# Attention on one core: the place of the second score of a step in TensorE's queue and in the ring of PSUM banks

## The chip, the core and the metric

The kernel runs on one core of a Trainium2 chip, in fp32. The time is the device time of one execution in microseconds (us). It computes two layers on a batch of 2 x 2048 tokens of width 512; the change touches only the attention of the second layer.

## What is computed

The first layer (a gated cumulative sum, an MLP with a layer norm) gives `x`. The second one normalises and modulates it, projects queries, keys and values, applies a rotation to the first head, and then, for 16 heads of width 32 and 2048 queries and keys:

```
scores = einsum("bqhd,bkhd->bhqk", qh, kh) / sqrt(hd)
scores = scores + bias[h, q, k]        # depends on k - q only, constant from a distance of 128
attn   = softmax(scores, axis=-1)
ctxv   = einsum("bhqk,bkhd->bqhd", attn, vh)
```

The output projection and an MLP follow. The exact softmax needs the maximum of each row of scores before any exponential of that row.

## The kernel before

The stages run one after another with a barrier between them: preparation, first layer, `project_qkv`, `attention`, `project_context`, `mlp`. Each engine's instruction stream is written by hand, and semaphores order the engines among each other.

`attention` works on 16 **pairs** of heads (`PAIRS`). A pair has 64 **steps** (`STEP`); step t is one tile of 128 keys by 512 queries for both heads of the pair. In a step TensorE computes two **scores**, `("score", t, 0)` and `("score", t, 1)` (128x512 each, `scores`, L1205). ScalarE takes the exponential of each from its bank (`probs<-ps`, L1305). GpSimd adds up exponentials for the denominators, one instruction over both heads for 40 of the 64 steps (L1426). After every second step TensorE multiplies older exponentials by the values (`product`, L1215); at some steps it also sums the added tiles (`total`, L1224). I call what lies between two products a **duo**: an even step and the odd one behind it.

In between, TensorE computes the row maxima's scores of the *next* pair. These are the **units**: 128 of them for each pair, 128 queries by 512 keys (`unit`, L1200), of which VectorE takes the maximum only (`mx`, L1342, or `trash`/`mx` with the bias added, L1337). In the last 8 steps the units belong to the pair after the next one. The finished maxima go through ScalarE and GpSimd (`m_hi`, `m_lo`, L1400) and by DMA into the rows of `q`; a pair's first score waits for that DMA (`m_in`).

A step is a **band step** when its tile touches the diagonal band where the bias varies (`segment(t)`); there VectorE first adds the bias into the score's bank (`add_band`, L1358), and only then does the exponential run. 22 of the 64 steps are band steps, and each has one unit (`COUNT`). The other 42 are plain, with two or three units, 20 and 22 of them. By duo, (units of the even step, units of the odd step), the pair runs: (1,3)(1,3)(1,2)(1,1)(1,1)(3,1)(2,1)(3,1)(2,1), seven times (3,2), (3,3), six times (2,3), (1,2)(1,3)(1,2)(1,3)(1,1)(1,1)(2,1)(3,1)(2,1).

`users(n, t)` lists scores and units of a step in one order. This list is the order of TensorE's queue and also hands out the banks: `bank` gives the i-th user of a pair bank (i mod 6), and before user i TensorE waits until user i-6 has been read (`bank_free`): its exponential for a score (`exp_done`), its maximum for a unit (`unit_max`). ScalarE takes the scores in order, VectorE the units and band additions in the order of the list. The two remaining banks hold products and sums. Before the change the order of a plain step is score 0, one unit, score 1, the other units; a band step, with its one unit, is score 0, score 1, unit.

Of the kernel before, what the change touches and what calls it, by code (L numbers as in the profile page):

```python
# [964 lines left out]
def attention(nc, g):  # L965
# [7 lines left out]
    with ctx:  # L973
# [104 lines left out]
        def users(n, t):  # L1078

            ahead = 1 if t < STEP - EARLY else 2  # L1080
            units = [("unit", ahead, FIRST[t] + i) for i in range(COUNT[t])]
            if isinstance(n, int) and n + ahead >= PAIRS:
                units = []
            between = min(max(len(units) - 1, 0), 1)
            return [("score", t, 0)] + units[:between] + [("score", t, 1)] + units[between:]

        def turns(n):

            return [(t, user) for t in range(STEP) for user in users(n, t)]
# [95 lines left out]
        def _(pe):  # L1185
# [42 lines left out]
            def pair(n, u):  # L1228
                begun = not isinstance(n, int) or n > 0
                pe.wait_ge(m_in, n * 128 + 128 + START)  # L1230
                i = 0
                for t in range(STEP):
                    for kind, x, y in users(n, t):
                        if kind == "unit" and y == 0:
                            pe.wait_ge(qk_in[(u + x) % SETS], (n + x) // SETS * 160 + 160 + START)
                        bank_free(n, i)
                        if kind == "score":
                            scores(n, u, x, y, bank(n, u, i))
                        else:
                            unit(n + x, (u + x) % SETS, y, bank(n, u, i))  # L1240
                        i += 1
                    if t == 1 and begun:
                        product(n - 1, (u - 1) % SETS, DUOS - 1)
                    if t % 2 == 1 and t >= 3:
                        product(n, u, (t - 3) // 2)
                    if t + STEP in SUM_AT and begun:
                        total(n - 1, *SUM_AT[t + STEP])
                    if t in SUM_AT:
                        total(n, *SUM_AT[t])
# [786 lines left out]
```

## Time and profile before

| | us |
|---|---|
| median of 3 runs (lowest, highest) | 3916.55 (3914.99, 3917.73) |
| the profiled execution | 3919.49 |
| its span, first to last instruction | 3917.7 |
| attention, opening units and pairs with units | about 1069 to 2881 |
| the last pair, without units | about 2881 to 3002 |

Read it like this: a duo is the time between the first score of an even step and that of the next even step. The pattern of a pair repeats from pair to pair, so one pair in the middle (the eighth, 1968.65 to 2085.20 us) stands for all.

### The profile page before, as it was taken

To read this page: it belongs to the slowest core of one execution; us is meant where nothing else is said; L and a number is where in the kernel's file an instruction comes from. 1 tells how busy PE (TensorE), PEld (TensorE's weight loads), DVE (VectorE), ACT (ScalarE), POOL (GpSimd) and SP (SyncE) were. 2 spreads that over 40 slices of the span, in tenths; PEclk is the share of its full clock that TensorE was granted. 3 is DMA by queue.
4 is the path that set the end of the run, shared out by engine and by line. 5 is a ranking of instruction groups with operands and counts; after the bars stand their busy time and mean duration, and the time that the engine had idled before them with its cause. 6 is when DMAs were issued, how large, how long until landed. Compare 5 with 4: busy or idle time off the path is not lost. (4 is left out here: it accounts for less than half of the span.)

```text
span 3917.7 us, 51244 instructions
## 1 busy us (share of the span) xinstructions
PE 3595.7 (92%) x17212; PEld 2249.3 (57%) x17212; DVE 2285.3 (58%) x4614; ACT 1463.0 (37%) x2602; POOL 2300.1 (59%) x1177
## 2 busy tenths in 40 slices
PE   6799998599699999999999999999985869999998
PEld 3677776477444444444444444444431758888787
DVE  3254645344498888888888888888851632222222
ACT  2111111222116566666666665656664021111111
POOL 1344443343218888888888888888886423333333
PEclk8899999799859999999999999999997989999999
DMA  6422231445630332123233213233002930000000
GB/s 240 137 98 95 68 125 43 158 177 192 185 77 8 68 66 63 40 44 69 63 66 69 50 30 66 63 69 66 12 18 62 333 116 33 32 32 32 32 32 33
DMA packets 188947, 319.52 MB, mean 82 GB/s; under 512 B 64371, under 2 KB 80915, under 8 KB 178839
## 3 DMA queue, kind: packets, MB, share of 16 engines
q1 hardware_dynamic: 180501, 310.88, 27.4%
q10 hardware_dynamic: 8256, 6.29, 0.7%
q8 instruction: 97, 1.59, 0.2%
q14 instruction: 93, 0.76, 0.1%
HBM read 219.18 MB, written 103.69 MB: 82 GB/s over the span
## 5 line engine op out<-in xcount | busy, mean ns | idle before, releaser
L1426 POOL TENSOR_TENSOR probs<-probs 128x1024 f32<-128x1024 f32 x640 | 1508.3, 2392 | 267.2 <-ACT probs L1305 265.5
L1305 ACT ACTIVATE probs<-ps 128x512 f32<-128x512 f32 x2048 | 1087.7, 601 | 707.7 <-DVE ps L1358 358.6
L1342 DVE TENSOR_REDUCE mx<-ps 128x1 f32<-128x512 f32 x1344 | 867.3, 684 | 129.2 <-PE ps L1200 127.0
L1200 PE MATMUL ps<-k,q 126*128 126x512 f32 x2048 | 823.8, 437 | 48.1 <-DMA v<-v_d 32.7
L1205 PE MATMUL ps<-q,k 128*128 128x512 f32 x2048 | 810.1, 430 | 37.9 <-DMA q<-m_lo 37.9
L1205 PEld LDWEIGHTS ps<-q,k 128*128 128x128 f32 x2048 | 373.8, 191 | 546.2 <-DVE mx L1342 157.6
L1215 PE MATMUL ps<-probs,v 128*32 128x512 f32 x4096 | 548.6, 608 | 3.8 <-ACT cx L1279 2.7
L1200 PEld LDWEIGHTS ps<-k,q 126*128 126x128 f32 x2048 | 403.4, 198 | 234.6 <-ACT probs L1305 88.7
L1337 DVE CUSTOM_DVE_ANT_0 trash<-ps,wide 128x512 f32<-128x512 f32 x704 | 471.2, 684 | 44.9 <-PE ps L1200 32.8
L1881 POOL TENSOR_TENSOR u_lo<-u,u_hi 128x512 fp32r<-128x512 f32 x128 | 175.8, 1375 | 447.6 <-DVE u_hi L1831 447.6
L1358 DVE TENSOR_TENSOR ps<-ps,wt 128x256 f32<-128x256 f32 (+2 forms) x704 | 278.3, 439 | 219.4 <-PE ps L1205 219.4
L1831 DVE CAST u_hi<-u 128x512 fp32r<-128x512 f32 x128 | 55.8, 440 | 509.8 <-ACT u L1776 509.8
L1776 ACT ACTIVATE u<-ps,b 128x512 f32<-128x512 f32 x128 | 88.3, 690 | 530.2 <-PE ps L59 514.5
L1224 PE MATMUL ps<-probs,ones 128*32 128x512 f32 x1536 | 202.1, 598 | 14.9 <-POOL probs L1426 14.9
L57 PE MATMUL ps<-h_hi,w_hi 128*128 128x512 f32 x512 | 201.2, 393 | 5.4 <-POOL h_lo L1876 4.9
L57 PE MATMUL ps<-w_hi,u_hi 128*128 128x512 f32 x512 | 200.6, 392 | 2.8 <-POOL u_lo L1881 2.8
L59 PE MATMUL ps<-h_hi,w_lo 128*128 128x512 f32 x512 | 200.2, 391 | 0.0
L58 PE MATMUL ps<-h_lo,w_hi 128*128 128x512 f32 x512 | 200.2, 391 | 0.0
L59 PE MATMUL ps<-w_hi,u_lo 128*128 128x512 f32 x512 | 199.3, 389 | 0.0
L58 PE MATMUL ps<-w_lo,u_hi 128*128 128x512 f32 x512 | 199.2, 389 | 0.0
L675 POOL TENSOR_TENSOR a_lo<-attn,a_hi 128x512 fp32r<-128x512 f32 x64 | 85.0, 1342 | 175.8 <-ACT a_hi L548 175.8
L1215 PEld LDWEIGHTS ps<-probs,v 128*32 128x32 f32 x4096 | 80.8, 108 | 173.0 <-ACT probs L1305 85.7
(211 smaller groups left out, 4735.6 us busy)
## 6 DMA issues: line engine op xcount, KB each, us to landing
rb<-ratio_d SPq DMA_DIRECT2D x128, 128.0 KB, 5.0
q<-q_hi_d SPq DMA_DIRECT2D x32, 512.0 KB, 9.1
k<-k_hi_d SPq DMA_DIRECT2D x32, 512.0 KB, 11.7
x<-x_d SPq DMA_DIRECT2D x16, 1024.0 KB, 5.5
xk<-in_x_t SPq DMA_DIRECT2D x8, 1024.0 KB, 11.4
xt<-in_x_chunks SPq DMA_DIRECT2D x8, 1024.0 KB, 7.4
y<-in_x_tiles SPq DMA_DIRECT2D x8, 1024.0 KB, 5.3
x_d<-z SPq DMA_DIRECT2D x8, 1024.0 KB, 4.3
```

Of the source, the lines that this page charges most:

```text
L57: pe.matmul(out, w_hi, x_hi, start=start, stop=False)
L58: pe.matmul(out, w_hi, x_lo, start=False, stop=False)
L59: return pe.matmul(out, w_lo, x_hi, start=False, stop=stop)
L1200: pe.matmul(out, q[0:MROW, u, a, qt * P:(qt + 1) * P], k[0:MROW, u, a, kc * CH:(kc + 1) * CH], start=True, stop=True).then_inc(unit_mm, 1)
L1205: pe.matmul(out, k[:, u, a, kt * P:(kt + 1) * P], q[:, u, a, qc * CH:(qc + 1) * CH], start=True, stop=True).then_inc(st_mm, 1)
L1215: mm = pe.matmul(av[HD * i:HD * i + HD, :], v[:, u, kd, HD * a:HD * a + HD], pe_ring[:, t % RING, a, :], start=kd == 0, stop=kd == QD - 1)
L1224: mm = pe.matmul(sums[HD * i:HD * i + HD, :], ones[:, :], half_sum(h, r, i // 2)[:, i % 2, :], start=r == 0, stop=r == ROUNDS - 1)
L1305: act.activation(pe_ring[:, t % RING, a, :], bank(n, u, at["score", t, a]), ACT.Exp).then_inc(exp_done, 1)
L1337: dve.tensor_tensor_reduce(out=trash[:, e % 2, :], in0=scores, in1=wide[:, u, a, at:at + CH], scale=1.0, scalar=-3.0e38, op0=ALU.add, op1= ...
L1342: dve.tensor_reduce(out, scores, AX.X, ALU.max).then_inc(unit_max, 1)
L1358: dve.tensor_tensor(near, near, wt[:, u, a, (lo - kt + 1) * P:(hi - kt + 2) * P], ALU.add).then_inc(band_added, 1)
L1426: pool.tensor_tensor(out, other, last, ALU.add).then_inc(added, 1)
```

## The change

In every step both scores now come first and all units behind them. That alters plain steps only: score 1 moves one place forward, and the first unit one place back, in TensorE's queue, in VectorE's list and in the ring of banks. Band steps are as before, and so is the last pair, which has no units. Numbers of instructions, data and semaphores are unchanged.

```diff
             units = [("unit", ahead, FIRST[t] + i) for i in range(COUNT[t])]
             if isinstance(n, int) and n + ahead >= PAIRS:
                 units = []
-            between = min(max(len(units) - 1, 0), 1)
-            return [("score", t, 0)] + units[:between] + [("score", t, 1)] + units[between:]
+            return [("score", t, 0), ("score", t, 1)] + units
```

## Rows read from the trace of the kernel before

**Rows 1.** The page: span, busy time of TensorE, granted clock in 40 slices.

```profile
span 3917.7 us, 51244 instructions
PE 3595.7 (92%) x17212; PEld 2249.3 (57%) x17212; DVE 2285.3 (58%) x4614; ACT 1463.0 (37%) x2602; POOL 2300.1 (59%) x1177
PEclk8899999799859999999999999999997989999999
```

**Rows 2.** Stretches: start:end, length, busy us (instructions) per engine, granted clock, DMA share, GB/s.

```profile
1968.65:2085.21 116.56, 113.33 (x609) 54.03 (x609) 96.61 (x220) 70.53 (x135) 99.48 (x46) 0.99 0.27 58
1968.65:1974.09 5.44, 5.43 (x25) 2.58 (x25) 3.46 (x8) 2.09 (x4) 2.96 (x2) 0.69 0.21 47
```

**Rows 3.** Timeline, TensorE's matmuls, a (3,2) duo: start, length, engine, line, operation.

```profile
2012.16 0.50 PE L1205 MATMUL ps<-q,k 128*128 128x512 f32 x1
2012.50 0.40 PE L1200 MATMUL ps<-k,q 126*128 126x512 f32 x1
...
2014.13 0.40 PE L1200 MATMUL ps<-k,q 126*128 126x512 f32 x1
2014.45 1.07 PE L1215 MATMUL ps<-probs,v 128*32 128x512 f32 x8
2015.45 0.50 PE L1205 MATMUL ps<-q,k 128*128 128x512 f32 x1
```

**Rows 4.** Timeline, TensorE's weight loads of the same duo.

```profile
2012.16 0.19 PEld L1205 LDWEIGHTS ps<-q,k 128*128 128x128 f32 x1 [0.84 <-DVE mx L1337]
2012.27 0.19 PEld L1200 LDWEIGHTS ps<-k,q 126*128 126x128 f32 x1
...
2013.91 0.19 PEld L1200 LDWEIGHTS ps<-k,q 126*128 126x128 f32 x1
```

**Rows 5.** Timeline, ScalarE and VectorE in the same duo.

```profile
2012.78 0.60 ACT L1305 ACTIVATE probs<-ps 128x512 f32<-128x512 f32 x1 [1.96 <-PE ps L1205]
2013.27 0.59 ACT L1305 ACTIVATE probs<-ps 128x512 f32<-128x512 f32 x1
2012.93 0.69 DVE L1342 TENSOR_REDUCE mx<-ps 128x1 f32<-128x512 f32 x1 [0.95 <-PE ps L1200]
```

**Rows 6.** Timeline, TensorE in an earlier (3,2) duo, one weight load held up.

```profile
2004.64 0.50 PE L1205 MATMUL ps<-q,k 128*128 128x512 f32 x1
2006.31 0.19 PEld L1205 LDWEIGHTS ps<-q,k 128*128 128x128 f32 x1 [0.19 <-DVE mx L1337]
2006.39 0.42 PE L1205 MATMUL ps<-q,k 128*128 128x512 f32 x1
2006.65 0.39 PE L1200 MATMUL ps<-k,q 126*128 126x512 f32 x1
2007.97 0.50 PE L1205 MATMUL ps<-q,k 128*128 128x512 f32 x1
```

**Rows 7.** Timeline, steps 14 to 17: VectorE's units and bands, the waits behind them.

```profile
1995.10 0.69 DVE L1337 CUSTOM_DVE_ANT_0 trash<-ps,wide 128x512 f32<-128x512 f32 x1 [0.16 <-issue]
1996.91 0.76 DVE L1358 TENSOR_TENSOR ps<-ps,wt 128x256 f32<-128x256 f32 x2
1998.08 0.19 PEld L1200 LDWEIGHTS ps<-k,q 126*128 126x128 f32 x1 [0.27 <-ACT probs L1305]
```

**Rows 8.** Timeline, the last weight load of the (3,3) duo.

```profile
2028.49 0.19 PEld L1200 LDWEIGHTS ps<-k,q 126*128 126x128 f32 x1 [0.31 <-DVE mx L1337]
```

**Rows 9.** Timeline, VectorE: the band additions of step 46.

```profile
2052.88 0.54 DVE L1358 TENSOR_TENSOR ps<-ps,wt 128x128 f32<-128x128 f32 x2
```

**Rows 10.** Timeline, the end of the pair: GpSimd from step 52 on, the next pair's start.

```profile
2065.90 9.43 POOL L1426 TENSOR_TENSOR probs<-probs 128x1024 f32<-128x1024 f32 x4 [1.97 <-ACT probs L1305]
...
2076.52 4.75 POOL L1426 TENSOR_TENSOR probs<-probs 128x1024 f32<-128x1024 f32 x2
2081.21 0.27 POOL L1400 TENSOR_TENSOR m_lo<-nt,m_hi 128x32 fp32r<-128x32 f32 x1
2085.20 1.22 PE L1205 MATMUL ps<-q,k 128*128 128x512 f32 x2 [2.08 <-DMA q<-m_lo]
```

## The prediction

> **What bounds the kernel now.** I read the page first. The clock's line stands at 9 through slices 13 to 30, where attention runs, and TensorE is busy for 92% of the span [rows 1]. Then one pair by its stretch: of 116.56 us TensorE is busy in 113.33, GpSimd in 99.48, VectorE in 96.61, ScalarE in 70.53, at a granted clock of 0.99, which is 2.4 GHz nearly throughout [rows 2]. A busy share alone doesn't make TensorE the bound, so I took a duo apart. In a (3,2) duo the first matmul starts at 2012.16, the second 0.34 later, the ninth at 2014.13: seven places in 1.63, or 0.233 a place. The product comes 0.32 behind the ninth, and the next duo 1.00 behind that, 3.29 in all [rows 3]. There is no gap in it: the middle of a pair runs at TensorE's own pace. What the ring of banks asks for is met there, but barely. The ninth matmul needs the bank of score 1 of the even step. That exponential ends at 2013.27 + 0.59 = 2013.86 [rows 5], and the weight load that carries the wait starts at 2013.91 [rows 4], 0.05 later, for a matmul at 2014.13.
>
> How late may a weight load be? After the product the first load is at 2012.16 and the second at 2012.27 [rows 4], and the second matmul starts 0.34 behind the first in place of 0.233 [rows 3]; so 0.11 of a load can't be hidden. A load that starts up to 0.11 ahead of its matmul's place costs nothing, a later one costs the difference. The earlier duo bears it out: a load at 2006.31, its matmul at 2006.39 and the next at 2006.65, so 0.26 for 0.233, and a duo of 3.33 for 3.29 [rows 6]. A hold-up of some 0.03 went through to the duo's end undiminished. I lean on that below.
>
> **The change part by part.** Nothing is added or removed; each altered step only swaps two places. I count from the duo's first matmul, places 0 to 8.
>
> *Score 1 from place 2 to place 1.* It is finished 0.23 sooner. ScalarE can't use that: the two exponentials start 0.49 apart (2012.78, 2013.27) although one lasts 0.60 [rows 5], so they are at ScalarE's pitch, and the score lies ready before its turn. Exponential of score 1: done 1.70 after the duo's start, before and after. Worth nothing, at most the 0.02 or so by which a backlogged ScalarE might start sooner.
>
> *First unit from place 1 to place 2.* VectorE was idle for 0.95 and started its maximum 0.43 behind the unit's matmul (2012.50, 2012.93) [rows 3, 5]. It will start 0.23 later, so will all of VectorE's work behind it. In a plain duo this is harmless: that maximum ends at 0.57 + 0.43 + 0.69 = 1.69.
>
> *The ring.* Place 6 waits for place 0, a score, as before. Place 7 waited for the unit at place 1, ready at 2012.93 + 0.69 = 2013.62, or 1.46. It now waits for score 1, ready at 1.70. Its load starts at 1.75 and its matmul at 1.86 at the earliest; its place is one ahead of the ninth's 1.97, so 1.74. **It comes 0.12 to 0.13 late**, and the product, and all of TensorE's queue, with it. Place 8 waited for 1.70 and now for 1.69 and stands at 1.86 + 0.23 = 2.09: no second hold-up. Queued behind the late matmul are the other unit and the product; they wait, nothing else passes them.
>
> The swap hurts so where a duo has eight places or more and starts with a plain step: seven (3,2), six (2,3), one (3,3), and the (3,1) duos at steps 10, 14 and 60. Duos of seven places have no place 7. In (1,2) and (1,3) duos the swap lies in the odd step, VectorE still works on the bands when its unit lands, and places 6 and 7 wait for the band step's scores as before: nothing.
>
> *What the end of a pair absorbs.* The next pair's first score waits for the maxima. TensorE was idle for 2.08 there, and the chain into it is GpSimd's: idle for 1.97 until the exponential of step 52, then 9.43, a scaling and 4.75 without a gap up to `m_lo` at 2081.21, then DMA [rows 10]. What is late before step 52 arrives in full at the next pair. What TensorE loses behind it, the (3,1) duo at step 60 among it, has up to 2.08 of cover and costs nothing; without that cover it would be 0.13 more.
>
> *Sum for a pair.* 16 duos before step 52 at 0.13: 2.08. Four of these (steps 20, 22, 40, 42) already have a hold-up like [rows 6] that the new one swallows: -0.09. The (3,3) duo has a tenth place, whose load at 2028.49 already waited for VectorE [rows 8]; VectorE is 0.23 later, so +0.11 over the 0.13. Steps 14 to 17: VectorE goes from a unit at 1995.10 through two more into the bands of step 15 at 1996.91 without idling, and their exponentials release the load at 1998.08 that waited for 0.27 [rows 7]. With VectorE 0.23 later this stretch can't hide it: I take +0.14, the rest being spent in waits that were there already. At step 46 the same handover occurs once more, the bands start at 2052.88 with no idle time ahead [rows 9]; VectorE is 0.23 later and TensorE 0.13, so +0.11. Together 2.08 - 0.09 + 0.11 + 0.14 + 0.11 = **2.35 us a pair**.
>
> Fifteen pairs carry units, the sixteenth none: 15 x 2.35 = 35 us. The profiled execution's 3919.49 (span 3917.7 and 1.8 around it) lies 2.9 above the median of 3916.55; I expect 3955 for a profiled one, and **3952** for the median, 0.9% slower.
>
> *Bounds.* Per duo, the late place costs no more than a whole place, 0.23: 16 x 0.23 x 15 = 55, and 3972. At the low end, the only hold-up of this kind that the trace shows costs 0.03 to 0.04 a duo [rows 6]; at 0.05 a duo, 12 us and 3928. I take 0.13, since each of its parts (1.70, 0.05, 0.11, 1.74) is read in the very duo.
>
> A rule of the Trainium skill speaks against that: TensorE: Matmul & The Clock Gate, section "Step-by-step: what each phase is for", says that weight loads are pulled ahead of matmuls in flight, so that the next tile's weights load while this one's matmul runs. By it the 0.22 between the load at 2013.91 and its matmul would be slack, and a load at 1.75 for a place at 1.74 might be hidden further than I allow. The second matmul's 0.34 behind its first says that 0.11 stays visible; the trace sides with me, on one kind of case.
>
> **The rivals.**
>
> *The ring absorbs it (same).* If ScalarE starts its second exponential sooner, or the load needs less than 0.11 at that place, 0.13 shrinks to 0.03 or less: 0.5 us a pair, 7 us, 3924. For it: only a few hundredths separate each of these times from the next. Against it: in [rows 6] 0.03 of delay came out as a duo 0.04 longer, so nothing behind the load takes it up. That the change does nothing, as plain duos would already be bound elsewhere, belongs here as well.
>
> *Faster.* ScalarE waits for scores after each product (1.96 in [rows 5]), and score 1 is ready 0.23 sooner. The wait is for score 0, though, whose place doesn't change. If the exponentials moved forward by 0.05 and the hold-ups of [rows 6] vanished with them, a pair would gain 0.09 at four duos and perhaps as much at bands: 3 us, 3914. More than 0.2% would need 0.52 a pair; no wait of that size hangs on score 1.
>
> *More than the ring: the clock.* Each pair's first duo runs at a mean granted clock of 0.69, so partly at 1.2 GHz, behind TensorE's wait for the maxima [rows 2, 10]. If the new hold-ups brought one further duo of each pair down to 1.2 GHz, each of nine places would cost at most a second 0.233, 2.1 us a pair: up to 31 on top, 3983. Against it: hold-ups of 0.27 and 0.31 stand in this pair [rows 7, 8] and its clock is 0.99 as a whole [rows 2]. The Trainium skill names such a mechanism: TensorE: Matmul & The Clock Gate, section "A second HAM failure mode: psum-queue depth-cycling", has the clock oscillate when TensorE idles briefly while it cycles through banks; this pair doesn't show it.
>
> *VectorE's delay runs on.* If its 0.23 isn't swallowed at steps 14 to 17 and 46 to 51 but stalls TensorE in full, 0.5 a pair more: 3960; this is inside my range.
>
> **How the numbers follow.** Forecast with its bounds 76%, same 12%, the clock 7%, faster 4%, a sum below its lower bound but still slower 1%. The range reaches from 3922, into the case of no change, to 3972, the upper bound; it leaves out half of the case of no change, the clock and faster, 17%. About 0.2% (7.8 us) is what a measurement of this kernel can tell from no change; so faster 0.04, same 0.12, slower 0.84.
>
> **What would show it.** After the change a (3,2) duo lasts 3.41 to 3.42 (3.29 before), with one weight load in it that waits for ScalarE's exponential, at the eighth place; the other places stay at 0.233. First maxima start 1.0 behind a duo's start in place of 0.77. The pair lasts 118.9, TensorE's wait for `m_in` at its end is about 2.0 still, and GpSimd's idle time before step 52's addition remains. Wrong would be the step on weight loads if the duo is 3.3, the step on the absorbing end if the pair grows by more than its duos before step 52, and the step on ScalarE's pitch if the second exponential starts less than 0.49 behind the first.

## The result and the profile after

The changed kernel takes 3949.09 us (median of 4 runs, 3947.1 to 3954.16) against 3916.11 (4 runs of the kernel before beside it): a ratio of 1.0086, 95% interval 1.0068 to 1.0103. It is 33 us slower; 3952 was forecast, in a range from 3922 to 3972.

The profiled execution took 3949.38 us. The code is one line shorter, so L1200, L1205, L1305, L1337, L1342 are now L1199, L1204, L1304, L1336, L1341.

The page, same lines as [rows 1]:

```profile
span 3947.6 us, 51244 instructions
PE 3622.4 (92%) x17212; PEld 2229.9 (56%) x17212; DVE 2282.5 (58%) x4614; ACT 1462.3 (37%) x2602; POOL 2300.8 (58%) x1177
PEclk8899999799869999999999999999998989999999
```

The same pair and its first duo by stretches, as in [rows 2]:

```profile
1979.90:2097.61 117.71, 114.66 (x609) 52.48 (x609) 96.43 (x220) 70.51 (x135) 99.52 (x46) 1.00 0.26 57
1979.90:1984.41 4.51, 4.46 (x24) 1.84 (x24) 3.23 (x8) 2.06 (x4) 3.15 (x2) 1.00 0.03 8
```

Nobody has more work: VectorE 96.43 for 96.61, ScalarE 70.51 for 70.53, GpSimd 99.52 for 99.48, and TensorE has 609 records as before. Its busy time is up all the same, 114.66 for 113.33: a matmul whose weight load waits shows as a longer matmul here, not as idle time. The pair is longer, 117.71 for 116.56, and its granted clock is 1.00 for 0.99, so the loss is waiting and not the clock. The first duo even got shorter, 4.51 for 5.44, at full clock; I come back to that.

The duo at step 24, TensorE's matmuls and, in the second fence, its weight loads (compare [rows 3, 4]):

```profile
2023.13 0.73 PE L1204 MATMUL ps<-q,k 128*128 128x512 f32 x2
2023.70 0.86 PE L1199 MATMUL ps<-k,q 126*128 126x512 f32 x3
2024.40 0.63 PE L1204 MATMUL ps<-q,k 128*128 128x512 f32 x2
2024.88 0.73 PE L1199 MATMUL ps<-k,q 126*128 126x512 f32 x2
2025.54 1.07 PE L1214 MATMUL ps<-probs,v 128*32 128x512 f32 x8
2026.54 0.50 PE L1204 MATMUL ps<-q,k 128*128 128x512 f32 x1
```

```profile
2023.12 0.30 PEld L1204 LDWEIGHTS ps<-q,k 128*128 128x128 f32 x2 [0.84 <-DVE mx L1336]
2023.47 0.66 PEld L1199 LDWEIGHTS ps<-k,q 126*128 126x128 f32 x3
2024.17 0.42 PEld L1204 LDWEIGHTS ps<-q,k 128*128 128x128 f32 x2
2024.88 0.30 PEld L1199 LDWEIGHTS ps<-k,q 126*128 126x128 f32 x2 [0.29 <-ACT probs L1304]
```

ScalarE and VectorE in it (compare [rows 5]; the first line holds both exponentials of step 24, the second is score 1's alone):

```profile
2023.74 1.09 ACT L1304 ACTIVATE probs<-ps 128x512 f32<-128x512 f32 x2 [2.04 <-PE ps L1204]
2024.24 0.59 ACT L1304 ACTIVATE probs<-ps 128x512 f32<-128x512 f32 x1
2024.13 0.69 DVE L1341 TENSOR_REDUCE mx<-ps 128x1 f32<-128x512 f32 x1 [1.03 <-PE ps L1199]
```

The eighth place (place 7, counted from 0) is the one with the wait. Score 1's exponential starts at 2024.24, still 0.50 behind score 0's, and ends at 2024.83, which is 1.70 after the duo's start, to the hundredth as before. The load waits for it and starts at 2024.88, 0.05 later; to keep its place (2024.87) it would have had to start by 2024.76. Its matmul is recorded at 2024.88 too, and the delay shows behind it: over the pairs the ninth matmul starts 2.09 after the duo's start (median; 1.97 before), so 0.33 behind the eighth in place of 0.233. The product moves with it. The duo lasts 3.41 for 3.29. VectorE's first maximum starts at 1.00 for 0.77.

Beside bands, steps 14 to 17 (compare [rows 7]), weight loads with a wait and the two band additions:

```profile
2005.79 0.19 PEld L1199 LDWEIGHTS ps<-k,q 126*128 126x128 f32 x1 [0.30 <-ACT probs L1304]
2006.77 0.19 PEld L1199 LDWEIGHTS ps<-k,q 126*128 126x128 f32 x1 [0.30 <-ACT probs L1304]
2009.25 0.30 PEld L1204 LDWEIGHTS ps<-q,k 128*128 128x128 f32 x2 [0.28 <-ACT probs L1304]
```

```profile
2005.78 0.69 DVE L1336 CUSTOM_DVE_ANT_0 trash<-ps,wide 128x512 f32<-128x512 f32 x1 [0.15 <-issue]
2006.39 1.28 DVE L1341 TENSOR_REDUCE mx<-ps 128x1 f32<-128x512 f32 x2
2007.59 0.76 DVE L1357 TENSOR_TENSOR ps<-ps,wt 128x256 f32<-128x256 f32 x2
```

Duo 14 is 0.49 longer (the load at 2005.79 waits for the exponential of band step 13, which is late because VectorE, set back by the swap in step 12, added that band later; the one at 2006.77 waits for score 1), and duo 16 is 0.24 shorter, because part of its own waits has been spent ahead of it.

The length of each duo, as the median over the 15 pairs with units, from the first matmul of its even step to that of the next:

| duos at steps | units | before | after | grows by |
|---|---|---|---|---|
| 18, 24, 26, 30 | (3,2) | 3.29 to 3.31 | 3.41 to 3.42 | 0.11 to 0.13 |
| 20 | (3,2) | 3.32 | 3.41 | 0.09 |
| 22, 28 (with a sum) | (3,2) | 4.19, 4.16 | 4.27, 4.27 | 0.08, 0.11 |
| 32 | (3,3) | 4.57 | 4.80 | 0.23 |
| 34, 38, 44 | (2,3) | 3.30 | 3.41 to 3.43 | 0.11 to 0.13 |
| 40 | (2,3) | 3.33 | 3.42 | 0.09 |
| 36, 42 (with a sum) | (2,3) | 4.15, 4.18 | 4.27 | 0.12, 0.09 |
| 10 | (3,1) | 3.91 | 4.04 | 0.13 |
| 14, 16 | (3,1), (2,1) | 3.09, 4.06 | 3.58, 3.82 | 0.49, -0.24 |
| 46 | (1,2) | 3.03 | 3.10 | 0.07 |
| 60 (behind step 52) | (3,1) | 3.94 | 4.28 | 0.34 |
| 62, up to the next pair's start | (2,1) | 5.03 | 4.70 | -0.33 |
| 2 to 8, 12, 48 to 58 | | | | 0.00, at most 0.01 |

The account over all pairs of the two profiled executions, spans 3917.7 and 3947.6, so 29.9: the duos from step 2 to 50 gave +31.7 (mean 91.24 for 89.14 a pair), the first duos -5.7 (4.84 for 5.22), the ends of the pairs (from step 52 on) +0.8, what lies ahead of the first pair and behind the fifteenth +3.1. The change hardly touches that last part, and over all twelve profiled executions of this document it lies anywhere between 2169.6 and 2182.1 us, so 3.1 says little. (In the profile before, the last unit ends at 2881, the time given above for the start of the last pair; its first score is at 2897.5.)

### The profile page after: what moved, and what is told of

The parts are those of the page before. It is cut to its first block and busy times, and to the rows that moved or that the text cites. A ratio compares the mean times of both kernels' runs of the same rounds, so it can differ in the third digit from the quotient of the medians.

```text
span 3947.6 us, 51244 instructions
## 1 busy us (share of the span) xinstructions
PE 3622.4 (92%) x17212; PEld 2229.9 (56%) x17212; DVE 2282.5 (58%) x4614; ACT 1462.3 (37%) x2602; POOL 2300.8 (58%) x1177
## 5 line engine op out<-in xcount | busy, mean ns | idle before, releaser
L1304 ACT ACTIVATE probs<-ps 128x512 f32<-128x512 f32 x2048 | 1087.0, 601 | 736.1 <-DVE ps L1357 377.6
L1341 DVE TENSOR_REDUCE mx<-ps 128x1 f32<-128x512 f32 x1344 | 868.5, 684 | 155.1 <-PE ps L1199 154.6
L1199 PE MATMUL ps<-k,q 126*128 126x512 f32 x2048 | 765.0, 447 | 49.9 <-DMA v<-v_d 32.5
L1204 PE MATMUL ps<-q,k 128*128 128x512 f32 x2048 | 701.6, 426 | 34.4 <-DMA q<-m_lo 34.4
L1204 PEld LDWEIGHTS ps<-q,k 128*128 128x128 f32 x2048 | 346.0, 189 | 524.3 <-DVE mx L1341 170.2
L1199 PEld LDWEIGHTS ps<-k,q 126*128 126x128 f32 x2048 | 386.2, 195 | 306.1 <-ACT probs L1304 167.2
L1336 DVE CUSTOM_DVE_ANT_0 trash<-ps,wide 128x512 f32<-128x512 f32 x704 | 471.7, 685 | 57.6 <-PE ps L1199 39.9
L935 POOL TENSOR_TENSOR qk_lo<-qk,qk_hi 128x512 fp32r<-128x512 f32 x64 | 84.9, 1340 | 160.5 <-DVE qk_hi L904 160.5
```

The lines of the kernel that those rows point to most:

```text
L1199: pe.matmul(out, q[0:MROW, u, a, qt * P:(qt + 1) * P], k[0:MROW, u, a, kc * CH:(kc + 1) * CH], start=True, stop=True).then_inc(unit_mm, 1)
L1204: pe.matmul(out, k[:, u, a, kt * P:(kt + 1) * P], q[:, u, a, qc * CH:(qc + 1) * CH], start=True, stop=True).then_inc(st_mm, 1)
L1304: act.activation(pe_ring[:, t % RING, a, :], bank(n, u, at["score", t, a]), ACT.Exp).then_inc(exp_done, 1)
L1336: dve.tensor_tensor_reduce(out=trash[:, e % 2, :], in0=scores, in1=wide[:, u, a, at:at + CH], scale=1.0, scalar=-3.0e38, op0=ALU.add, op1= ...
L1341: dve.tensor_reduce(out, scores, AX.X, ALU.max).then_inc(unit_max, 1)
```

## The experiments

Each kernel is timed against the kernel before on the same chip; duo lengths are medians over the pairs of its profiled execution, as above.

### The swap in the even steps alone, and in the odd steps alone

```diff
-            between = min(max(len(units) - 1, 0), 1)
+            between = min(max(len(units) - 1, 0), 1) if t % 2 == 1 else 0
```

> Only the even steps have the new order; odd steps keep score 0, unit, score 1, units. Ring theory: the cost of the change comes from place 7 of a duo, which waits for the user at place 1. In a duo that starts with a plain step that user is now score 1, read out 0.24 later than the unit was. This needs the swap in the even step alone, so nearly the whole cost appears: (3,2) and (2,3) duos 3.42 us, time 3943 to 3951. Rival, every swapped step costs alike: 21 of the 42 plain steps are swapped, so half, about 3932.

Measured: 3946.41 us against 3917.86, 1.0071 (1.0057 to 1.0085). The duo at step 24 lasts 3.43, 34 3.41, 14 3.57: every duo from step 2 on is within 0.02 of the changed kernel's.

The same line with `t % 2 == 0`:

> Only the odd steps have the new order. Ring theory: place 1 of a duo is still a unit, place 7 waits for its maximum as before, place 8 for score 1's exponential as before: (3,2) and (2,3) duos stay at 3.29 to 3.33 us, time 3914 to 3920. Rival, every swapped step costs alike: half the cost, about 3932.

Measured: 3916.85 against 3917.86, 0.9997 (0.9988 to 1.0006); duos 24 and 34 last 3.29 and 3.28. Half of the swapped steps make all of the cost in the duos (28.6 us in the time) and the other half none. Weight loads at step 24; first the kernel with the even steps swapped, whose duo starts at 2021.62, from place 7 on, then the one with the odd steps swapped, which starts at 2007.03, from place 5 on:

```profile
2023.37 0.19 PEld L1205 LDWEIGHTS ps<-q,k 128*128 128x128 f32 x1 [0.30 <-ACT probs L1305]
2023.48 0.19 PEld L1200 LDWEIGHTS ps<-k,q 126*128 126x128 f32 x1
2024.04 0.16 PEld L1215 LDWEIGHTS ps<-probs,v 128*32 128x32 f32 x8 [0.36 <-ACT probs L1305]
```

```profile
2008.07 0.42 PEld L1205 LDWEIGHTS ps<-q,k 128*128 128x128 f32 x2
2008.55 0.43 PEld L1200 LDWEIGHTS ps<-k,q 126*128 126x128 f32 x2
2009.33 0.16 PEld L1215 LDWEIGHTS ps<-probs,v 128*32 128x32 f32 x8 [0.35 <-issue]
```

In the first, place 7 holds score 1 of the odd step and not a unit, and waits just the same: what counts is who was at place 1. This pair doesn't tell the ring from VectorE's late start, though: only the even step's unit delays VectorE's first maximum. The next two groups do.

### The ring's order apart from the queue's

`users` gets a flag `queue`. TensorE walks one order and takes each user's bank and wait from its place in the other; ScalarE and VectorE follow the ring.

```diff
-            between = min(max(len(units) - 1, 0), 1)
+            between = min(max(len(units) - 1, 0), 1) if not (queue) else 0
...
-                    for kind, x, y in users(n, t):
+                    for kind, x, y in users(n, t, True):
+                        i = first + users(n, t).index((kind, x, y))
```

> TensorE's queue has the new order, the ring of banks the old one. Ring theory: in a (3,2) duo score 1 of the odd step now stands at place 6 (1.51 us) and needs the bank of the first unit, whose maximum ends at 1.69: 0.34 late or more, so 3.64 us a duo and up to 3.8 where the first maximum is one with the bias; a (2,3) duo 0.11 to 0.27 more. Together about 4.6 us a pair, 3975 to 3995. Rival, the order in the queue alone makes the cost (VectorE starts 0.23 later): as the changed kernel, 3949.

The other way round (`not (not queue)`), the ring new and the queue old:

> The ring of banks has the new order, TensorE's queue the old one, so VectorE's first maximum of a duo is not late. Ring theory: in a (3,2) duo the unit at place 6 needs the bank of score 1 (read out at 1.70, place at 1.51): 0.35 late, 3.64 us; a (2,3) duo 0.13 more; about 3.8 us a pair, 3965 to 3980. Rival, VectorE's late start is the cause: no cost, 3916.

Measured: queue new 3984.23 us, 1.0165 (1.0148 to 1.0182); ring new 3970.21, 1.0128 (1.0111 to 1.0145), both against 3917.77. Both halves of the change are dearer alone than together. In the second VectorE's first unit isn't moved in TensorE's queue at all, and the cost is half as much again and more (52 us for 33). The two costs don't add up to that of the change, as each of these kernels makes a wait at place 6 that the change itself doesn't have. Weight loads of the duo at step 24, first with the queue new (starts at 2040.72), then with the ring new (2038.60):

```profile
2041.75 0.19 PEld L1205 LDWEIGHTS ps<-q,k 128*128 128x128 f32 x1
2042.46 0.19 PEld L1205 LDWEIGHTS ps<-q,k 128*128 128x128 f32 x1 [0.53 <-DVE mx L1343]
2044.36 0.19 PEld L1205 LDWEIGHTS ps<-q,k 128*128 128x128 f32 x1 [0.84 <-DVE mx L1338]
```

```profile
2039.65 0.19 PEld L1205 LDWEIGHTS ps<-q,k 128*128 128x128 f32 x1
2040.35 0.19 PEld L1200 LDWEIGHTS ps<-k,q 126*128 126x128 f32 x1 [0.51 <-ACT probs L1306]
2042.26 0.19 PEld L1205 LDWEIGHTS ps<-q,k 128*128 128x128 f32 x1 [0.84 <-DVE mx L1338]
```

With the queue new the load at place 6 waits for VectorE's maximum until 1.74 after the start (expected: the maximum ends at 1.69). With the ring new it waits for score 1's exponential until 1.75 (expected: its end at 1.70). The duos last 3.64 and 3.66 (3.64 expected), those at steps 20 and 22 with the queue new 3.81 and 4.66. The waits fall where the place in the ring and the time of its release put them.

### A shorter exponential of score 1

```diff
-                        act.activation(pe_ring[:, t % RING, a, :], bank(n, u, at["score", t, a]), ACT.Exp).then_inc(exp_done, 1)
+                        w = CH // 2 if a and not segment(t) else CH
+                        act.activation(pe_ring[:, t % RING, a, 0:w], bank(n, u, at["score", t, a])[:, 0:w], ACT.Exp).then_inc(exp_done, 1)
```

Both kernels leave out half of the exponential of score 1 in plain steps, so their output isn't that of the computation; the unwritten half is zeroed once at the start. First the order of before:

> The order of before; the exponential of score 1 of plain steps runs over 256 of its 512 columns, so that part of the computation is left out (those columns are zero). TensorE still sets the pace of a duo: 3912 to 3917. It is the measure for the next one.

Measured: 3918.70 against 3917.77, 1.0001 (0.9991 to 1.001); its duos are those of before. Then the new order:

> The new order, with the same short exponential of score 1 in plain steps (the rest of its columns is left out). Its bank is free 0.21 us sooner, at 1.49 in place of 1.70, ahead of the 1.58 that place 7 needs. Ring theory: (3,2) and (2,3) duos are back at 3.29, only the duos beside bands and the tenth place of (3,3) stay late, some 6 us over short_before, about 3920. Rival, VectorE's late start is the cause: the whole 33 us stays, 3947.

Measured: 3922.57 against 3917.77, 1.0008 (0.9999 to 1.0018). The medians of the two short kernels differ by 3.9 us in place of 33; their ten runs each spread over some 10 us, so 3.9 is not clear of noise, but it is far from 33. The weight loads of the duo at step 24 (starts at 2005.82) have no wait left: the two exponentials end at 1.49. VectorE is as late as in the changed kernel, its first maximum starts at 1.02:

```profile
2006.17 0.66 PEld L1199 LDWEIGHTS ps<-k,q 126*128 126x128 f32 x3
2006.88 0.42 PEld L1204 LDWEIGHTS ps<-q,k 128*128 128x128 f32 x2
2007.37 0.40 PEld L1199 LDWEIGHTS ps<-k,q 126*128 126x128 f32 x2
2008.13 0.16 PEld L1214 LDWEIGHTS ps<-probs,v 128*32 128x32 f32 x8 [0.36 <-issue]
```

```profile
2006.44 0.87 ACT L1305 ACTIVATE probs<-ps 128x512 f32<-128x512 f32 x2 [2.17 <-PE ps L1204]
2006.84 1.89 DVE L1342 TENSOR_REDUCE mx<-ps 128x1 f32<-128x512 f32 x3 [0.95 <-PE ps L1199]
```

The duo lasts 3.30. What stays is VectorE's share: 0.23 at the tenth place of (3,3), 4.80 for 4.57; 3.37 for 3.10 at step 14, with 4.02 for 4.07 behind it; 3.22 for 3.02 at step 46; 0.59 a pair from step 2 to 50, or 9 us. Why only 3.9 show in the medians is open. In the profiled executions 1 of 15 first duos was long here and 11 in `short_before` (below), but those two executions aren't typical: the one here, 3916.01, is the second fastest of its ten, and that of `short_before`, 3923.65, the slowest. In the changed kernel itself some of these terms overlap with the delay of place 7 and are smaller (0.07 for 0.20 at step 46).

### Where in the pair it costs

Steps 18 to 45 alone (`if not 18 <= t < 46`):

> Only steps 18 to 45 (duos (3,2), (3,3), (2,3)) have the new order. Ring theory: 12 duos at 0.08 to 0.13 and the (3,3) duo at 0.24, with step 30 0.13 and step 46 0.07 behind them: 1.76 us a pair, 26 in all, 3942; less some 5 if first duos at half clock become fewer here as well. Rival, the neighbourhood of bands carries most of the cost (steps 10 to 17 and 46): under 3930.

Measured: 3943.0 against 3917.86, 1.0062 (1.0048 to 1.0076). Steps 2 to 50 take 90.88 for 89.14, so 1.74 a pair where 1.76 was worked out.

Steps 52 to 63 alone (`if t < 52`):

> Only steps 52 to 63 have the new order. Theory of the end that absorbs: the duo at step 60 grows by 0.34 us as it did in the changed kernel, TensorE's wait for the maxima shrinks by as much, and no pair gets longer. On top, the first duo of a pair took 5.4 us in 11 of 15 pairs before and in 5 after (4.5 in the others). If the shorter wait is what spares TensorE the half clock there, this kernel has few long first duos too and gains about 0.4 us a pair, 3910. Rival, the end is not covered: 15 x 0.34, 3921. Rival, the long first duos are chance: 3916.

Measured: 3916.82 against 3917.86, 0.9996 (0.9987 to 1.0005). The duo at step 60 is 4.28 for 3.94, and the pair isn't longer. The eighth pair's end, GpSimd and then TensorE (compare [rows 10]):

```profile
2072.62 4.74 POOL L1426 TENSOR_TENSOR probs<-probs 128x1024 f32<-128x1024 f32 x2
2077.31 0.26 POOL L1400 TENSOR_TENSOR m_lo<-nt,m_hi 128x32 fp32r<-128x32 f32 x1
```

```profile
2076.63 0.74 PE L1205 MATMUL ps<-q,k 128*128 128x512 f32 x2
2078.49 1.07 PE L1215 MATMUL ps<-probs,v 128*32 128x512 f32 x8
2081.31 0.73 PE L1205 MATMUL ps<-q,k 128*128 128x512 f32 x2 [1.75 <-DMA q<-m_lo]
```

The wait is 1.75 for 2.08: it took up the 0.34. The expectation's part on the clock failed, 3916.82 for 3910: of 15 first duos 9 were long (mostly some 5.4), 10 in the kernel before (the expectation has 11), 5 in the changed one. This shorter wait alone doesn't spare TensorE the half clock. What decides it is open (last section). A long one costs some 0.9 us, and one of those before lasts 6.76; that is where the 5.7 us of the account above come from.

### Using the wait at the pair's start

The order of before; the pair's last product moves ahead of the next pair's wait.

```diff
+                if begun:
+                    product(n - 1, (u - 1) % SETS, DUOS - 1)
                 pe.wait_ge(m_in, n * 128 + 128 + START)
...
-                    if t == 1 and begun:
-                        product(n - 1, (u - 1) % SETS, DUOS - 1)
```

> The order of before, and the last product of a pair stands ahead of the next pair's wait for its maxima in place of behind step 1. TensorE is idle there for about 2.1 us a pair, and the product takes 1.0. Theory (that wait is GpSimd's and the DMA's, TensorE has room in it): each of 15 pairs gets 1.0 us shorter, and with the shorter wait fewer first duos run at half clock, 0.4 more: about 3897; without the effect on the clock 3901. Rival, the first duo is bound elsewhere and the product's room is lost again: 3916.

Measured: 3894.09 against 3917.91, 0.9942 (0.9929 to 0.9956). TensorE at the end of the eighth pair:

```profile
2063.66 1.06 PE L1215 MATMUL ps<-probs,v 128*32 128x512 f32 x8
2065.42 1.06 PE L1215 MATMUL ps<-probs,v 128*32 128x512 f32 x8 [0.70 <-ACT probs L1305]
2066.80 0.74 PE L1205 MATMUL ps<-q,k 128*128 128x512 f32 x2 [0.31 <-DMA q<-m_lo]
```

The first duo takes 3.65, and none of the 15 is a long one. Their mean is 3.70 for 5.22, which is 22.8 us of the 23.8: the product's 1.0 is gone from it and so is the half clock. Steps 2 to 50 take 89.18 and steps 52 to 61 take 16.58, as before (89.14, 16.58).

Then the sum of step 1 ahead of that product as well:

```diff
                 if begun:
+                    total(n - 1, *SUM_AT[STEP + 1])
                     product(n - 1, (u - 1) % SETS, DUOS - 1)
...
-                    if t + STEP in SUM_AT and begun:
+                    if t + STEP in SUM_AT and begun and t > 1:
```

> The order of before, and ahead of the next pair's wait for its maxima stand both the last product of the pair and, ahead of it, the sum that stood behind step 1. The sum needs additions up to step 59 only, which end 1.8 us before TensorE falls idle, so it fills the time until the last exponential. Theory: TensorE has some 2.4 us there in all; the product took 1.0 of it and gave 23.8 us, the sum takes 0.85 and fits: 15 x 0.85 = 13 us more, about 3881. Rival, bands and exponentials set the length of the first duos once TensorE has less to do, so the sum's time is lost again at steps 1 to 5: about 3894, no better than the product alone.

Measured: 3887.36 against 3919.11, 0.9915 (0.9902 to 0.9929), between the two expected times. The first duo is down by 1.09 more, to 2.56, but the duo at step 2 is up from 3.84 to 4.36. There the load of place 6 waits for a band step's exponential, and an earlier duo start only makes that wait longer:

```profile
1956.87 0.19 PEld L1205 LDWEIGHTS ps<-q,k 128*128 128x128 f32 x1 [0.26 <-DVE mx L1343]
1958.06 0.19 PEld L1200 LDWEIGHTS ps<-k,q 126*128 126x128 f32 x1 [1.00 <-ACT probs L1306]
```

Of what the first duo gains some 0.5 are lost at step 2. Still, this version is faster than both kernels.

## Why the prediction was right, and where it was not

**What bounds the kernel.** Held. The middle duos run at TensorE's pace; from the second matmul on they start some 0.23 apart where nothing waits, in every kernel here.

**ScalarE's pitch.** Held. Score 1 is ready 0.23 sooner and its exponential ends at 1.70 as before, started 0.50 behind score 0's. `short_before`, where that exponential is shorter and nothing waits for it, gained nothing.

**The ring at place 7.** Held, in its cause and its size: 0.12 to 0.13 forecast, 0.11 to 0.13 measured in the duos without a hold-up before. The split of ring and queue moved the wait to place 6 and to its forecast length, and `short_after` took it away. One detail differs: the held-up matmul is recorded at 1.75, beside its load, and not at 1.86; the missing 0.11 stands behind it, and the ninth starts at 2.09 as forecast. How late a weight load may be came out as worked out, too: in [rows 6] a load 0.08 ahead of its matmul's place cost 0.03, here one 0.01 behind it cost 0.12, and in `queue_new` one 0.23 behind it cost 0.35. So of the lead of 0.22 at which loads run when nothing waits, only about 0.11 could be used up. The rule of the Trainium skill that I weighed (TensorE: Matmul & The Clock Gate, section "Step-by-step: what each phase is for") says that weight loads are pulled ahead of matmuls in flight; the lead of 0.22 agrees with it, but it hid none of this delay.

**Duos with a hold-up already.** Right: steps 20, 40, 42 and 22 grew by 0.08 to 0.09, not by 0.13.

**Beside the bands.** The terms were somewhat too large: 0.25 measured for 0.27 at steps 14 to 17, 0.07 for 0.11 at step 46, 0.23 for 0.24 at step 32. At steps 14 to 17 the path was another one. The forecast had 0.13 at duo 14 and 0.14 at duo 16, through the bands of step 15. Measured were 0.49 and -0.24: VectorE's delay reached ScalarE two steps sooner, through the bands of step 13, and held up a load at place 4 of duo 14. That the sum agrees so well is in part luck. `short_after` shows why such terms don't add up: at step 46 VectorE's lateness costs 0.20 when TensorE isn't late itself, and 0.07 when it is. The rival in which VectorE's delay runs on in full, 0.5 a pair more, didn't occur. Together with duos at 0.11 for 0.13 the sum was 2.10 a pair and not 2.35, or 31.7 us for 35.

**The end that absorbs.** Right: the pairs' ends changed by 0.8 us in all, `tail_only` cost nothing, and GpSimd still idles for 2.10 before step 52's addition. TensorE's wait at the end is 1.79, where about 2.0 was forecast. The size inside it was wrong: the duo at step 60 grew by 0.34 and not by 0.13, since step 59 has bands whose exponentials VectorE's lateness delays too, as those of step 13 do ahead of step 14; the forecast had this at neither place. The 2.08 of cover took it up.

**The clock.** The rival with one more duo at half clock didn't occur: the pair shown ran at a granted clock of 1.00, though its weight loads wait for some 0.3 us once a duo and TensorE loses 0.12 by it. The Trainium skill (TensorE: Matmul & The Clock Gate, "A second HAM failure mode: psum-queue depth-cycling") has a kernel whose clock oscillates when TensorE idles briefly while it cycles through banks; delays of this size don't bring it about here. What did occur I had not foreseen: 5 of 15 first duos partly at half clock for 10, which gave 5.7 us back in the profiled executions. The pair lasts 117.71 and not the 118.9 forecast: its duos from step 2 on gave some 2.1 and not 2.35, and its first duo is 0.93 shorter.

**The total.** The forecast had 35 us in the duos, and they gave 31.7. The medians differ by 33.0, the two profiled spans by 29.9, since the profiled execution of the kernel before is 3.4 slower than the median beside it. How many first duos were long in the other executions isn't on record, so whether the 5.7 belongs to the medians is open. That 33 is so near to 35 is in part luck: the first duos and the stages outside the pairs move the time by some microseconds either way, and neither was in the sum.

## What to carry to other kernels

In a ring of n banks each place waits for the reader of the place n before it. So don't ask only whether a result is there sooner, but when its reader lets go of the bank: swapping two users moves the release under a later place, and here TensorE, which sets the pace, passed the 0.12 on in full. Compare the reader's end plus 0.05 and 0.11 (the way to the load and the lead that it needs, as measured in this kernel) with the place that needs the bank, duo by duo; the slack of the old order (here 0.12 against -0.12) is read straight from the trace. And look where the pacing engine idles once per round: work that is ready then, put ahead of the wait, brought 24 and 32 us, where no order within a step that was tried brought anything.

## What was not expected of the hardware

Whether the first duo of a pair ran at 1.2 GHz for a part or at 2.4 GHz throughout changed from pair to pair within one execution. The long ones last 5.34 to 6.77 us, mostly some 5.4, at a mean granted clock of about 0.69 (0.54 to 0.56 where they last 6.6 and more), the others 4.51 at 1.00 (3.65 and 2.56 in the kernels of the last row). TensorE's wait ahead of it (median) and the number of long first duos of 15, one profiled execution each, so that kernels and executions can't be told apart here. The very first pair, with no product of an earlier pair in its first duo, counts as not long; it takes 4.39 or 4.40 in every kernel, at a granted clock of 0.50.

| kernel | wait, us | long |
|---|---|---|
| before, `short_before`, `odd_only`, `middle_only` | 2.08 to 2.12 | 10, 11, 10, 8 |
| `short_after` | 1.86 | 1 |
| `queue_new`, `ring_new` | 1.86, 2.01 | 7, 8 |
| after, `even_only` | 1.80, 1.79 | 5, 5 |
| `tail_only` | 1.78 | 9 |
| `early_before`, `early_both` | 0.31, 0.34 | 0, 0 |

The short waits of the last row have none; among the others the length of the wait doesn't order the counts. What else decides is open.
